# An adaLN transformer block: last stage with a PSUM residual and gate-scaled expert weights, and a placed projection input

**Trace summary.** One profiled execution on the slowest core, in us unless ns is written; L12 is line 12 of the kernel. 1 busy time (PEld: TensorE's weight loads), 2 busy tenths in 40 slices (PEclk: granted clock), 3 DMA queues, 4 the chain that ended last, 5 costly groups with the idle time before them and its releaser, 6 DMA issues. The chain is left out here.

```text
span 3041.3 us, 42552 instructions
## 1 busy us (share of the span) xinstructions
PE 2872.8 (94%) x16692; PEld 2026.8 (67%) x16692; DVE 1528.6 (50%) x3062; ACT 1047.4 (34%) x1443; POOL 1384.0 (46%) x702
## 2 busy tenths in 40 slices
PE   4999999999999999799999999999999959999997
PEld 2788888888888888555555555555555447777775
DVE  4232223222313122366666666666666447777875
ACT  1322321132213111255555555555555521211211
POOL 2322322242225111367776677776777722433342
PEclk8999999999999999899999999999999979999997
DMA  7444343343336444445544444444455163345341
GB/s 240 181 161 161 127 180 111 111 149 128 132 144 194 176 166 151 125 109 120 121 113 112 116 112 112 113 113 112 117 119 120 48 210 110 111 141 156 120 139 42
DMA packets 153935, 404.91 MB, mean 133 GB/s; under 512 B 21756, under 2 KB 57012, under 8 KB 152712
## 3 DMA queue, kind: packets, MB, share of 16 engines
q1 hardware_dynamic: 123416, 292.05, 28.0%
q10 hardware_dynamic: 30320, 110.15, 16.2%
HBM read 270.41 MB, written 131.20 MB: 132 GB/s over the span
## 5 line engine op out<-in xcount | busy, mean ns | idle before, releaser
L1082 ACT ACTIVATE prob<-ps_s 128x1024 f32<-128x1024 f32 (+3 forms) x768 | 598.6, 812 | 471.6 <-PE ps_s L1201 396.1
L782 PE MATMUL ps_u<-h_hi,w_hi 128*128 128x512 f32 x1536 | 620.6, 404 | 1.9 <-POOL h_lo L550 1.6
L782 PE MATMUL ps_u<-h_lo,w_hi 128*128 128x512 f32 x1536 | 608.8, 396 | 0.0
L782 PE MATMUL ps_u<-h_hi,w_lo 128*128 128x512 f32 x1536 | 608.8, 396 | 0.0
L1038 POOL TENSOR_TENSOR added<-added,prob 128x2048 f32<-128x2048 f32 (+1 forms) x128 | 550.0, 4297 | 10.8 <-ACT prob L1082 10.5
L544 POOL TENSOR_TENSOR w_lo<-w_raw,w_hi 128x1024 fp32r<-128x1024 f32 x93 | 222.8, 2396 | 490.2 <-ACT w_hi L612 490.2
L673 DVE SCALAR_TENSOR_TENSOR qk_lo<-ps_u,bias_col,qk_hi 128x512 fp32r<-128x512 f32 x128 | 96.0, 750 | 595.4 <-ACT qk_hi L588 595.4
L1125 DVE TENSOR_REDUCE part_high<-ps_r 128x1 f32<-128x512 f32 x496 | 329.8, 686 | 83.9 <-PE ps_r L1171 75.4
L1121 DVE CUSTOM_DVE_ANT_0 ps_r<-ps_r,row_mask 128x384 f32<-128x384 f32 (+1 forms) x500 | 309.1, 632 | 80.4 <-PE ps_r L1171 68.4
L1171 PE MATMUL ps_r<-k_st,q_st 96*128 96x512 f32 (+1 forms) x1008 | 322.7, 374 | 18.8 <-DMA v_sb<-v_tok 9.2
L782 PEld LDWEIGHTS ps_u<-h_lo,w_hi 128*128 128x128 f32 x1536 | 289.3, 188 | 70.2
(11 more groups left out here) (196 smaller groups left out, 3602.4 us busy)
## 6 DMA issues: line engine op xcount, KB each, us to landing
w_raw<-w_cols SPq DMA_DIRECT2D x72, 512.0 KB, 6.3
qk_split<-qk_hi SPq DMA_DIRECT2D x64, 512.0 KB, 2.6
qk_split<-qk_lo SPq DMA_DIRECT2D x64, 512.0 KB, 4.1
q_st<-qk_split ACTq DMA_DIRECT2D x60, 512.0 KB, 7.6
k_st<-qk_split ACTq DMA_DIRECT2D x60, 512.0 KB, 13.8
xn<-in_L_attn_x SPq DMA_DIRECT2D x8, 2048.0 KB, 13.0
v_tok<-v_out SPq DMA_DIRECT2D x32, 512.0 KB, 4.4
wm<-in_L_wmod SPq DMA_DIRECT2D x8, 2048.0 KB, 7.9
```

Of the source, the lines that this page charges most:

```text
L782: last = nc.tensor.matmul(ps_u[u % 2][:], w[:, m, k], h[:, k, tok], start=k == 0 and j == 0, stop=k == KT - 1 and j == 2)
L1082: nc.scalar.activation(prob[:, buffer_of(t, k), 2 * pair:2 * pair + 2, off:], ps_s[pair][:, :, off:], ACT.Exp, scale=SCALE).then_inc(exp_d ...
```

**Starting point.**

- median of 3 runs: 3042.66 us (3041.66 to 3043.7)
- profiled execution, its own time: 3043.05 us
- its span: 3041.3 us
- TensorE matmul (PE) busy: 2872.8 us, 94% of the span
- VectorE (DVE) busy: 1528.6 us, 50%
- ScalarE (ACT) busy: 1047.4 us, 34%
- GpSimd (POOL) busy: 1384.0 us, 46%
- mean granted TensorE clock: 0.975 of full speed

**Computes.**

```python
x = L0_attn_x
mod = (_silu(L0_c) @ L0_wmod).reshape(L0_c.shape[0], 6, 1, -1)
sa, ca, ga, sb, cb, gb = (mod[:, 0], mod[:, 1], mod[:, 2], mod[:, 3], mod[:, 4], mod[:, 5])
ga = (2 * (ga >= 0) - 1) * jnp.maximum(jnp.abs(ga), 0.25)
gb = (2 * (gb >= 0) - 1) * jnp.maximum(jnp.abs(gb), 0.25)
h = _layernorm(x, axis=-1) * (1 + ca) + sa
x = x + ga * attention(h)             # q, k, v projections, causal softmax, out @ Wo.T + bo
h = _layernorm(x, axis=-1) * (1 + cb) + sb
x = x + gb * ffn(h)
# ffn: 4 experts of rank 16; logits = h @ router_w.T; softmax over the 2 largest gives gates;
# mid = h @ A (expert, rank); delta = sum over experts of gates * (mid @ B) * 4
```

**Patch.** In `finish` the attention result is biased and gated in its PSUM bank, and the sum with x is written into res; the bank is handed back after the third of these operations instead of the first. The separate tiles att_y and delta are gone. The MLP gate of a batch is multiplied into the up weights once per batch (`scale_up`), which are then split into high and low parts on the spot (`up_head`, `up_rest`; two buffers each), so that the expert result is added from PSUM straight into res by VectorE; GpSimd's addition is gone, and res is what is stored. The low part has 128 rows, the lower 64 of them zero, instead of 64. The layernorm of a chunk's first half is moved ahead of the gates of the chunk before it, and the copy of mid between the variance and the normalization of the second half. The store of a chunk is issued ahead of the next attention loads. In `project` an unused tile is put ahead of h_hi, so that h_hi starts at the same offset modulo 512 bytes as the weight tiles.

```diff
+                weights_at = -(-nc.sbuf_base // 32) * 32
...
+        LINE = 512
+        room = (s["weights_at"] - nc.sbuf_base) % LINE
+        if room:
+            sb("room", [P, room], mybir.dt.uint8)
...
-        shared = -(-nc.sbuf_base // 32) * 32
         inv = sb("inv", [P, NB, HEADS * L // P])
-        up_lo = nc.alloc_sbuf_tensor_at("up_lo", [ER, D], F32R, offset=shared)
-        assert NB * HEADS * L // P == D
-        up_hi = sb("up_hi", [2 * ER, D], F32R)
-        gates_bc = sb("gates_bc", [P, 2, 2, D])
+        up_hi = [sb(f"up_hi{i}", [2 * ER, D], F32R) for i in range(2)]
+        up_lo = [sb(f"up_lo{i}", [2 * ER, D], F32R) for i in range(2)]
+        gates_bc = sb("gates_bc", [P, 2, D])
+        mlp_bc = sb("mlp_bc", [P, D])
...
-        att_y = sb("att_y", [P, HV, BANK])
...
-        delta = sb("delta", [P, T, D])
+        up_scaled = sb("up_scaled", [2 * ER, D])
...
-        wo_in = [xn[:, 0], xn[:, 1], delta[:, 0], delta[:, 1]]
-        wo_in += [res[RES - 1][:, i] for i in range(T)]
+        wo_in = [rows[:, i] for rows in (xn, res[1], res[2]) for i in range(T)]
...
             def load_gates(b):
-                src = gate_rows[b:b + 1].to_broadcast([P, 2, D])
-                sp.dma_start(gates_bc[:, :, b % 2], src).then_inc(gates_loaded, 16)
+                sp.dma_start(gates_bc[:, b % 2], gate_rows[b, 0:1].to_broadcast([P, D])).then_inc(gates_loaded, 16)
+                if b > 0:
+                    sp.wait_ge(up_scaled_done, b)
+                sp.dma_start(mlp_bc[:], gate_rows[b, 1:2].to_broadcast([P, D])).then_inc(mlp_loaded, 16)
...
             for n in range(NC + 1):
+                if n > 0:
+                    for a in range(T):
+                        sp.wait_ge(out_ready, UN * (n - 1) + HV * (a + 1))
+                        sp.dma_start(tokens(out, n - 1, a), res[(n - 1) % RES][:, a]).then_inc(out_stored[a], 16)
                 if n + 3 < NC:
                     sp.wait_ge(at_lo_done, n + 3)
                     load_at(n + 3)
                 if n > 0:
                     for a in range(T):
-                        sp.wait_ge(out_ready, T * (n - 1) + a + 1)
-                        sp.dma_start(tokens(out, n - 1, a), delta[:, a]).then_inc(out_stored[a], 16)
+                        sp.wait_ge(out_stored[a], 16 * n)
                     if n + 2 < NC:
                         load_res(n + 2)
-                    if n % CPB == 0 and batch_of(n) + 1 < NB:
-                        load_gates(batch_of(n) + 1)
-            for a in range(T):
-                sp.wait_ge(out_stored[a], 16 * NC)
+                if n % CPB == 0 and n + CPB < NC:
+                    load_gates(batch_of(n) + 1)
...
+            for i in range(2):
+                nc.gpsimd.memset(up_lo[i][ER:2 * ER].bitcast(F32), 0.0).then_inc(up_zero, 1)
+            pool.wait_ge(up_zero, 2)
...
-            def add_residual(n, a):
-                pool.wait_ge(d_free, UN * n + HV * (a + 1))
-                nc.gpsimd.tensor_tensor(delta[:, a], delta[:, a], res[n % RES][:, a], ALU.add).then_inc(out_ready, 1)
...
+            def up_head(b):
+                act.wait_ge(up_scaled_done, b + 1)
+                nc.scalar.copy(up_hi[b % 2][:], up_scaled[:]).then_inc(up_hi_done, 1)
+            up_head(0)
...
+                if n % CPB == CPB - 1 and n + 1 < NC:
+                    up_head(batch_of(n + 1))
...
-                y, r = att_y[:, hv], res[n % RES][:, a, cols]
+                y, r = ps_y[u % 2], res[n % RES][:, a, cols]
                 if u == 0:
                     dve.wait_ge(gates_loaded, 16 * (batch_of(n) + 1))
                 dve.wait_ge(y_done, UN * n + u + 1)
-                nc.vector.tensor_tensor(y, ps_y[u % 2], bo_bc[:, cols], ALU.add).then_inc(y_free, 1)
-                dve.wait_ge(y_free, UN * n + u + 1)
-                chain.link(nc.vector.tensor_tensor(y, y, gates_bc[:, 0, batch_of(n) % 2, cols], ALU.mult))
+                nc.vector.tensor_tensor(y, y, bo_bc[:, cols], ALU.add).then_inc(y_biased, 1)
+                dve.wait_ge(y_biased, UN * n + u + 1)
+                chain.link(nc.vector.tensor_tensor(y, y, gates_bc[:, batch_of(n) % 2, cols], ALU.mult))
                 if u == 0:
                     dve.wait_ge(res_loaded[n % RES], 16 * (n // RES + 1))
-                nc.vector.tensor_tensor(r, r, y, ALU.add).then_inc(x1_ready, 1)
-            def layernorm(n, a):
+                nc.vector.tensor_tensor(r, y, r, ALU.add).then_inc(y_free, 1)
+            def layernorm(n, a, between=None):
                 r = res[n % RES]
-                dve.wait_ge(x1_ready, UN * n + HV * (a + 1))
+                dve.wait_ge(y_free, UN * n + HV * (a + 1))
                 for hv in range(2):
                     chain.link(nc.vector.bn_stats(stats[:, hv], r[:, a, hv * (D // 2):(hv + 1) * (D // 2)]))
                 chain.link(nc.vector.bn_aggr(mean_var[:, a], stats[:].rearrange("p a b -> p (a b)")))
                 nc.vector.tensor_scalar_add(mean_var[:, a, 1:2], mean_var[:, a, 1:2], EPS).then_inc(var_ready, 1)
+                if between is not None:
+                    keep_mid(between)
...
+            def scale_up(b):
+                dve.wait_ge(mlp_loaded, 16 * (b + 1))
+                nc.vector.tensor_tensor(up_scaled[:], up_t[:], mlp_bc[:], ALU.mult).then_inc(up_scaled_done, 1)
+            def up_rest(b):
+                dve.wait_ge(up_hi_done, b + 1)
+                nc.vector.tensor_tensor(up_lo[b % 2][0:ER], up_scaled[0:ER], up_hi[b % 2][0:ER].bitcast(F32), ALU.subtract).then_inc(up_lo_done, 1)
             def experts(n, units):
                 for u in units:
                     a, hv = divmod(u, HV)
-                    cols = slice(hv * BANK, (hv + 1) * BANK)
-                    if hv == 0 and n > 0:
-                        dve.wait_ge(out_stored[a], 16 * n)
+                    r = res[n % RES][:, a, hv * BANK:(hv + 1) * BANK]
                     dve.wait_ge(d_done, UN * n + u + 1)
-                    nc.vector.tensor_tensor(delta[:, a, cols], ps_d[u % 2], gates_bc[:, 1, batch_of(n) % 2, cols], ALU.mult).then_inc(d_free, 1)
+                    nc.vector.tensor_tensor(r, ps_d[u % 2], r, ALU.add).then_inc(out_ready, 1)
...
+            scale_up(0)
...
+                fresh = ahead and batch_of(n + 1) > batch_of(n)
                 if n > 0:
                     experts(n - 1, range(HV))
                 if n + 2 < NC:
                     divide(n + 2)
+                if fresh:
+                    scale_up(batch_of(n + 1))
                 if ahead:
                     residual(n + 1, 0)
                 if n > 0:
                     experts(n - 1, range(HV, UN))
+                if fresh:
+                    up_rest(batch_of(n + 1))
                 if ahead:
                     residual(n + 1, 1)
+                    layernorm(n + 1, 0)
                 gates(n)
                 if ahead:
                     residual(n + 1, 2)
-                    layernorm(n + 1, 0)
                     residual(n + 1, 3)
-                keep_mid(n)
-                if ahead:
-                    layernorm(n + 1, 1)
+                    layernorm(n + 1, 1, between=n)
+                else:
+                    keep_mid(n)
             experts(NC - 1, range(UN))
...
+                if n % CPB == 0:
+                    pe.wait_ge(up_lo_done, batch_of(n) + 1)
+                    pe.wait_ge(up_zero, 2)
                 for u in units:
                     a, hv = divmod(u, HV)
                     tok, cols = slice(a * P, (a + 1) * P), slice(hv * BANK, (hv + 1) * BANK)
                     if UN * n + u > 1:
-                        pe.wait_ge(d_free, UN * n + u - 1)
-                    nc.tensor.matmul(ps_d[u % 2], mid_t[:, tok], up_hi[:, cols], start=True, stop=False)
-                    nc.tensor.matmul(ps_d[u % 2], mid_t[0:ER, tok], up_lo[:, cols], start=False, stop=True).then_inc(d_done, 1)
+                        pe.wait_ge(out_ready, UN * n + u - 1)
+                    nc.tensor.matmul(ps_d[u % 2], mid_t[:, tok], up_hi[batch_of(n) % 2][:, cols], start=True, stop=False)
+                    nc.tensor.matmul(ps_d[u % 2], mid_t[:, tok], up_lo[batch_of(n) % 2][:, cols], start=False, stop=True).then_inc(d_done, 1)
```

More of the change, by code:

```diff
@@ L1353, in finish @@
         wo_turned, wo_hi_done, wo_lo_done = sem("wo_turned"), sem("wo_hi_done"), sem("wo_lo_done")
-        bc_loaded, gates_loaded, const_ready = sem("bc_loaded"), sem("gates_loaded"), sem("const_ready4")
+        bc_loaded, gates_loaded, mlp_loaded, const_ready = sem("bc_loaded"), sem("gates_loaded"), sem("mlp_loaded"), sem("const_ready4")
         mod_loaded, mod_turned, mod_ready = sem("mod_loaded4"), sem("mod_turned"), sem("mod_ready")
@@ L1360, in finish @@
         res_loaded = [sem(f"res_loaded{i}") for i in range(RES)]
-        y_done, y_free, x1_ready = sem("y_done"), sem("y_free"), sem("x1_ready")
+        y_done, y_free = sem("y_done"), sem("y_free")
```

(24 more changed lines are left out.)

**Outcome.** Change in run time: -2.2%.

The changed kernel takes 2974.44 us (median, 2971.44 to 2976.03), against 3042.16 us for the kernel before beside it: a ratio of 0.9778 with a 95% interval of 0.9764 to 0.9793, 68 us less. The profiled execution has a span of 2972.8 us against 3041.3.

A forecast was written before the change was run, and what follows sets the result against it. The prediction took TensorE to bound both changed stages. From 3042.7 us it took 40 for the last stage and 31 for the projections, giving 2972; it predicted 2974 us, range 2960 to 3007.

The forecast's parts named there:

- the step on the last stage's limit: Last stage: TensorE, busy for 94% of the span, bounds it, its matmuls stopping only briefly between pieces of work.
- the new order of VectorE's work: Last stage: normalization ahead of the gates and mid's copy in the rstd wait help remove the 15 us xn wait.
- the pace of the projections: Projections: equal operand offsets modulo 512 speed 4608 matmuls by about 0.007 us each, 31 us; chance 7 in 10.
- the shorter up product: Last stage, expert product: four 128-row matmuls take 0.91 us instead of 1.69, twice in 16 chunks: 25 us.
- the wait for xn: Last stage: the transposes' wait for normalized rows, 1.0 us a chunk, counted as gone: 15 us.
- the tail: End of the kernel: loses GpSimd's final addition and some slow matmuls, about 5 us.
- banks freed later: Output projection: stalls about 3 us a chunk; with no placement gain, about 3051 us; chance of ending slower 0.02.

**Why the prediction was right in its time and wrong about one cause.**

The forecast was 2974 us and the kernel takes 2974.4. The sum came out, but the step on the last stage's limit was wrong, and with it what the new order of VectorE's work was to do; two terms were also off in size. That the total agrees so closely is in part luck.

**The main cause.** Two independent things make the 68 us. 26 us come from the projections, whose input now lies at the weights' offset modulo 512 bytes. The other 42 to 44 come from the last stage, and there it is the residual computed in PSUM that opens the way: added to the kernel before together with the up product's low part of 128 rows (padded with zeros, instead of 64) it took the time from about 3042 to 3007.65 us, while the 128 rows alone left it at 3041.26, so 33.6 us hang on it, what the 128 rows give once it is there included. The residual in PSUM without the 128 rows was not tried in the kernel before.

**Right: the pace of the projections.** The prediction read the uneven spacing of equal matmuls, 0.234 against 0.227 us, as an effect of the unequal offsets, at odds of 7 in 10. Without the placement the changed kernel took 3000.13 us, and the spacing was 0.234 again; with both tiles moved together to the offset where the input had been slow it stayed fast. The term was put at 31 us and measured 26: the difference of 0.007 us was taken over all 4608 matmuls, but after the change some 650 of them still follow their neighbour at 0.230 us or more. The median duration of a matmul went from 397 to 389 ns, and the stage from 1183.9 to 1157.6 us.

**Wrong: what limited the last stage.** The prediction said that TensorE bounds it, and priced the shorter up product at 25 us by itself and the wait for xn, the normalized rows, at another 15, to be removed by the new order of VectorE's work. Before the change the 32.9 us that a chunk took were set by VectorE and GpSimd together. VectorE's additions and multiplications of two SBUF operands stood still while GpSimd worked: 4.83 us for an addition that otherwise takes 0.69. GpSimd's additions waited for VectorE in turn (43.5 us in 300), so the two held each other up, whatever TensorE did. TensorE's 94% busy share hid this, since its work filled about 31.5 us of a chunk. The test is that shortening TensorE's work alone gave 3041.26 us, ratio 0.9997, with the wait for xn grown from 7.8 to 18.5 us in 300.

TensorE's granted clock doesn't explain the gain either. In the kernel before it fell to 0.50 of full speed (1.2 GHz) four times between 2600 and 2940 us, for 3.4 to 6.8 us each, each time within 1 us after TensorE had waited 1.2 us for xn; in the changed kernel it stayed at 1.00 from 2503 to 2946 us. But before the change these stretches cost nothing: the four chunks with one and the four behind them took 32.9 us in the mean, and so did the four others. With 128 rows alone eight of twelve chunks had such a stretch, and a chunk still took 32.9.

**Wrong: the order.** In the prediction the first half's layernorm ahead of the gates, and the copy of mid inside the wait for rstd, were what removes the wait. With the old order put back the changed kernel took 2972.68 us, the same. Of 3.5 us of waiting for a PSUM bank and 1.9 us of waiting for xn in 300 us, each order has one. What removed the wait was that the residual's operations read PSUM: 0.70 and 0.69 us each instead of 1.51 and 1.24 in the mean, about 5.4 us less of VectorE's time per chunk. In the kernel before, with the old order, the residual in PSUM (and the 128 rows) brought the wait for xn to 0.7 us in 300.

**Mis-sized: the 128 rows.** Put at 25 us, they are worth 18.4 in the changed kernel (2992.8 us with 64 rows) and nothing before it. Four up matmuls save 0.66 to 0.7 us, not 0.78: ahead of the transposes they took 1.60 us with 64 rows and not 1.69, and behind them they take 1.01 with 128 rows and not 0.91. A part of the rest is waited away on VectorE.

**Why the sum came out all the same.** 25 and 15 us were meant to be two gains of TensorE; they are one limit removed (VectorE beside GpSimd) and a second lowered (TensorE's work per chunk). The second pays only once the first is gone: 18.4 us with it, nothing without. The first pays in part by itself, since with 64 rows the changed kernel is at 2992.8, which is 24 us less than before beyond the placement's 26 (the scaled weights and the rest of the change included). Together with the tail (8.5 us less from the last projection matmul to the end, put at 5) the last stage gave about 44 us where 40 were forecast. The mis-sizes, 5 us too many for the projections and 4 too few here, cancelled by luck. What the scaled weights, the GpSimd addition left out and the earlier store are worth by themselves was not tried; together with the order they make up what is left: the kernel with residual in PSUM and 128 rows, less the placement's 26 us, would be at about 2982, and the changed one is at 2974. These 8 us or so lie at the ends of the stage and not in its even chunks, which take 30.0 us there and 30.1 here: 6 between the first and the last output-projection matmul (485.1 against 479.0 us) and 2.6 behind it (32.3 against 29.7).

The prediction also feared that banks freed later would stall the output projection by about 3 us in every chunk. It waited for one three times in the whole stage, 3.5 us together.

**What to carry to other kernels.**

An engine that is busy for almost the whole period need not be the one that sets it: look for operations that are stretched beside another engine, and ask what the waiting engine would gain if its own work were shorter (here nothing until VectorE was freed, then 18 us). If VectorE and GpSimd work at the same time, let VectorE read one operand from PSUM where it can: equal shapes took 0.7 us here instead of up to 4.8. When equal matmuls follow at different paces in two stages, compare where their operands start in SBUF.

**What the runs showed of the hardware.**

- TensorE's pace depends on the offsets of its two operands to each other: with the moving operand 416 bytes off the weights modulo 512, matmuls of 128x512 follow every 0.234 us, with equal offsets every 0.227, at the full granted clock (1.00 in both stretches, 2.4 GHz). Over the stage that is 26 us of 1184. Only these two cases, 416 bytes and none, were measured.
- Matmuls that alternate between 128 and 64 rows on the same columns follow every 0.43 us, with 128 rows throughout every 0.23: the half-empty low part costs more than a full one padded with zeros. The weight load of the other form starts late each time, in the mean by 0.30 us ("PEld ps_d L1709 <- issue: 10.8, 36, 0.4" in the waits of the kernel before: 36 times, 10.8 us).
- The Trainium skill, page "TensorE: Matmul & The Clock Gate", section "The mechanism", says of weight loads that they overlap with matmuls in flight "only when row_grp differs". Here the measurement decides otherwise: loads of the same 128 rows overlap (in the changed kernel one starts at 2708.39 us, with the matmul of the same start, and the next matmul follows 0.23 us later), and those that change between 128 and 64 rows wait.
- VectorE operations of two SBUF operands end about 0.5 us after the GpSimd operation that they met (0.54 us behind one of 4.39 us, 0.55 behind one of 5.02).
- The mean granted clock from 2600 to 2900 us was 0.97 in the kernel before, where TensorE waited for xn in most chunks, and 1.00 in the changed kernel, where it did not. In the kernel before it fell to 0.50 (1.2 GHz) at 2651 us, for one, behind a wait of 1.19 us for xn.
